# Attention row maxima from 64-query tiles set side by side on the two halves of the rows

## The diff under test

The triangular mask shrinks to 64 columns, the same on both halves of the partitions. The queries of a head are taken as four tiles of 64, numbered 0 to 3. In the late part, tile 3 against keys 64 to 255 goes on rows 0 to 63, and tile 2 against keys 0 to 191 on rows 64 to 127, both in the same 192 columns; the last 64 of them hold both diagonals. In the early part, tile 3 against keys 0 to 63 and tile 0 against keys 0 to 63 share rows 0 to 63, and tile 1 against keys 0 to 127 has rows 64 to 127. So tile 3 has its maximum from two parts. VectorE reduces the early part to two maxima per head, and two new operations per unit join the parts; a constant that is 0 on one half of the rows and -3.0e38 on the other picks which rows take the extra part. The two transposes of the maxima become three products with columns of the identity that put the queries back into order.

```diff
+HP = P // 2
+FAR = -3.0e38
...
-        maskb = sb("maskb", [P, P], BF16)
+        maskb = sb("maskb", [P, HP], BF16)
+        upper = sb("upper", [P, 2])
...
+        mxe = sb("mxe", [P, 2, HU, 2])
+        mxl = sb("mxl", [P, 2, HU])
...
             for m in (ident, identb):
                 pool.affine_select(out=m[:, :], in_=m[:, :], compare_op=ALU.not_equal, fill=1.0, base=0,
                                    pattern=[[-1, P]], channel_multiplier=1).then_inc(s_cst, 1)
-            pool.affine_select(out=maskb[:, :], in_=maskb[:, :], compare_op=ALU.is_ge, fill=BIG, base=0,
-                               pattern=[[-1, P]], channel_multiplier=1).then_inc(s_cst, 1)
+            pool.wait_ge(s_cst, 20)
+            for i in range(2):
+                m = maskb[i * HP:(i + 1) * HP, :]
+                pool.affine_select(out=m, in_=m, compare_op=ALU.is_ge, fill=BIG, base=0,
+                                   pattern=[[-1, HP]], channel_multiplier=1).then_inc(s_cst, 1)
             pool.wait_ge(s_cst, CONSTANTS)
             pool.memset(KP[KQ:P, 0:2, :, :], 1.0).then_inc(s_ones, 1)
             pool.wait_ge(s_ones, 1)
...
             dve.memset(ONES, 1.0)
+            for i in range(2):
+                dve.memset(upper[i * HP:(i + 1) * HP, i:i + 1], 0.0)
+                dve.memset(upper[(1 - i) * HP:(2 - i) * HP, i:i + 1], FAR)
...
                 if unit_ok(v):
                     row_max(v, k + 2, 1)
+                    join_max(k % 2)
...
                 b = kv % 2
                 need(dve, s_p1, v * 4 + (2 * g + 1))
                 need(dve, s_mt, v - 1)
-                m = mx[:, b, :].rearrange("p (t h) -> p t h", t=TT)[:, :, GH * g:GH * (g + 1)]
-                dve.tensor_reduce(m[:, 1, :],
-                                  S1[:, 0:1024].rearrange("p (h q) -> p h q", h=GH), AX, ALU.max).then_inc(s_mx, 1)
+                hs = slice(GH * g, GH * (g + 1))
+                late = S1[:, 0:1024].rearrange("p (b c) -> p b c", b=2)[:, :, 0:6 * HP]
+                dve.tensor_reduce(mxl[:, b, hs].rearrange("p (b h) -> p b h", b=2),
+                                  late.rearrange("p b (h q) -> p b h q", h=2), AX, ALU.max).then_inc(s_mx, 1)
                 need(dve, s_p1, v * 4 + (2 * g + 2))
-                dve.tensor_reduce(m[:, 0, :],
-                                  S1[:, 1024:1536].rearrange("p (h q) -> p h q", h=GH), AX, ALU.max).then_inc(s_mx, 1)
+                dve.tensor_reduce(mxe[:, b, hs, :],
+                                  S1[:, 1024:1536].rearrange("p (h c q) -> p h c q", h=GH, c=2), AX, ALU.max).then_inc(s_mx, 1)
+
+            def join_max(b):
+
+                dve.drain()
+                for t, top in ((0, mxe[:, b, :, 1]), (1, mxl[:, b, :])):
+                    dve.scalar_tensor_tensor(out=mx[:, b, t * HU:(t + 1) * HU], in0=mxe[:, b, :, 0], scalar=upper[:, t:t + 1],
+                                             in1=top, op0=ALU.add, op1=ALU.max).then_inc(s_mj, 1)
 
             expand(0)
             prologue(dve, synth, slot)
...
                 if g == 0:
                     need(pe, s_qp[r], (lap + kv // RING + 1) * 96)
                 need(pe, s_mx, v * 4 + (2 * g - 1))
+                halves = ((0, 3, 1), (1, 2, 0))
                 for hh in range(0, GH, 2):
-                    dst = S1[:, hh * S:(hh + 2) * S].rearrange("p (h q) -> p h q", h=2)[:, :, P:S]
-                    mm(dst, identb[:, :], maskb[:, :].rearrange("p (o k) -> p o k", o=1).to_broadcast([P, 2, P]),
+                    bank = S1[:, hh * S:hh * S + 6 * HP]
+                    mm(bank.rearrange("p (h q) -> p h q", h=2)[:, :, 2 * HP:3 * HP], identb[:, :],
+                       maskb[:, :].rearrange("p (o k) -> p o k", o=1).to_broadcast([P, 2, HP]),
                        start=True, stop=False, skip_group_check=True)
-                for j in range(GH):
-                    h = GH * g + j
-                    ins = mm(S1[:, j * S:(j + 1) * S], QP[0:KQ, r, h, P:S], KP[0:KQ, r, h, :],
-                             start=False, stop=True, skip_group_check=True)
+                    for j in range(2):
+                        for side, q, k0 in halves:
+                            ins = mm(bank[side * HP:(side + 1) * HP, j * 3 * HP:(j + 1) * 3 * HP],
+                                     QP[0:KQ, r, GH * g + hh + j, q * HP:(q + 1) * HP],
+                                     KP[0:KQ, r, GH * g + hh + j, k0 * HP:(k0 + 3) * HP],
+                                     start=False, stop=True, skip_group_check=True)
                 ins.then_inc(s_p1, 1)
 
             def scores_early(v, kv, g):
...
                 if g == 0:
 
                     need(pe, s_ms, v)
-                mm(S1[:, 1024:1536].rearrange("p (h q) -> p h q", h=GH), identb[:, :],
-                   maskb[:, :].rearrange("p (o k) -> p o k", o=1).to_broadcast([P, GH, P]),
+                mm(S1[:, 1024:1536].rearrange("p (h c q) -> p h c q", h=GH, c=2)[:, :, 1, :], identb[:, :],
+                   maskb[:, :].rearrange("p (o k) -> p o k", o=1).to_broadcast([P, GH, HP]),
                    start=True, stop=False, skip_group_check=True)
                 for j in range(GH):
-                    h = GH * g + j
-                    ins = mm(S1[:, 1024 + j * P:1024 + (j + 1) * P], QP[0:KQ, r, h, 0:P], KP[0:KQ, r, h, 0:P],
-                             start=False, stop=True, skip_group_check=True)
+                    h, at = GH * g + j, 1024 + j * P
+                    for side, q, c, width in ((0, 3, 0, 1), (1, 1, 0, 2), (0, 0, 1, 1)):
+                        ins = mm(S1[side * HP:(side + 1) * HP, at + c * HP:at + (c + width) * HP],
+                                 QP[0:KQ, r, h, q * HP:(q + 1) * HP], KP[0:KQ, r, h, 0:width * HP],
+                                 start=False, stop=True, skip_group_check=True)
                 ins.then_inc(s_p1, 1)
 
             def scores_exp(u, k, g):
...
                     scores_exp(u, k, 0)
                 if unit_ok(u + 1):
 
-                    need(pe, s_mx, (u + 2) * 4)
-                    for tt in range(TT):
-                        ins = pe.transpose(S1[0:HU, 1024 + tt * P:1024 + (tt + 1) * P],
-                                           mx[:, (k + 1) % 2, tt * HU:(tt + 1) * HU], ident[:, :])
+                    need(pe, s_mj, (u + 2) * 2)
+                    for at, n_, m0 in ((0, P, 0), (P, HP, HP), (P + HP, HP, 0)):
+                        ins = mm(S1[0:HU, 1024 + at:1024 + at + n_], mx[:, (k + 1) % 2, (at // P) * HU:(at // P + 1) * HU],
+                                 ident[:, m0:m0 + n_], start=True, stop=True, skip_group_check=True)
                     ins.then_inc(s_mt, 1)
                 if unit_ok(v):
                     scores_late(v, k + 2, lap, 0)
```

More of the change, by code:

```diff
@@ L43 @@
 WD_OFF = [0, 3 * LW[0], 3 * (LW[0] + LW[1]), 3 * sum(LW)]
-CONSTANTS = 21
+CONSTANTS = 22
 WD_W = 3 * sum(LW) + LVL[2][0] * LVL[2][1]
@@ L246, in tower @@
         s_mx = sem("s_mx")
+        s_mj = sem("s_mj")
         s_mt = sem("s_mt")
```

## What the kernel has to compute

```
w = jnp.einsum('bhqd,bhkd->bhqk', q, k) / dk
mask = jnp.tril(jnp.ones((S, S), dtype=x.dtype))
w = jax.nn.softmax(w * mask - (1.0 - mask) * NEG_BIG, axis=-1)
a = jnp.einsum('bhqk,bhkd->bhqd', w, v)
```

## Where the time went without the edit

| | |
|---|---|
| median of 3 runs | 595.6 us (593.28 to 597.12) |
| the profiled execution's own time | 596.58 us |
| its span in the trace | 594.8 us |
| PE busy, share of the span | 510.7 us, 86% |
| PEld busy | 425.8 us, 72% |
| DVE busy | 381.4 us, 64% |
| ACT busy | 339.0 us, 57% |
| POOL busy | 333.4 us, 56% |
| chain that ended last, by engine | PE 61%, ACT 15%, DVE 9%, issue 8% |
| granted TensorE clock, mean over the span | 0.948 of full speed |

### Profiler output for the unedited kernel

How to read it: one execution, slowest core, us unless ns; L and a number is a source line. 1 busy time by engine, 2 the same in 40 slices (tenths; PEclk the granted TensorE clock), 3 DMA queues, 4 the chain that set the end, 5 groups by cost and what they waited for, 6 DMA issues and landing times.

```text
span 594.8 us, 13543 instructions
## 1 busy us (share of the span) xinstructions
PE 510.7 (86%) x4494; PEld 425.8 (72%) x4494; DVE 381.4 (64%) x667; ACT 339.0 (57%) x544; POOL 333.4 (56%) x463
## 2 busy tenths in 40 slices
PE   2993888999999999999999997883566789999996
PEld 2692677778777787777877776562466788888885
DVE  6485546667777878777887787563246545665653
ACT  1200233377676776667766774625726558788771
POOL 8020224277777877778777774524365464756760
PEclk9896989999999999999999998987779989999998
DMA  8400023378578676786766855604042334444421
GB/s 247 167 2 0 1 53 63 55 126 129 111 116 128 108 118 112 110 133 107 114 113 106 129 125 104 97 28 169 1 161 90 106 100 144 149 141 159 141 71 36
DMA packets 75347, 62.02 MB, mean 104 GB/s; under 512 B 7296, under 2 KB 70832, under 8 KB 75312
## 3 DMA queue, kind: packets, MB, share of 16 engines
q1 hardware_dynamic: 74464, 61.37, 48.1%
q10 hardware_dynamic: 848, 0.19, 0.2%
HBM read 23.52 MB, written 4.19 MB: 47 GB/s over the span
## 4 chain that ended last, share of the span: by engine, by line
PE 61%; ACT 15%; DVE 9%; issue 8%; POOL 3%; DVEq 2%; ACTq 1%; POOLq 0%
PE PO L1316 6%; PE PM L1201 4%; PE S L1293 4%; PE PM L1396 4%; PE S L1266 4%; PE PM L1203 4%; PE PM L1202 4%; ACT S L823 3%; PE S L1262 3%; PE PO L1228 2%; PE S L1277 2%; PE S L1247 2%; PE S L1282 2%; ACT hN L812 2%; PE S L1297 2%
## 5 line engine op out<-in xcount | busy, mean ns | idle before, releaser
L494 POOL TENSOR_SCALAR_AFFINE_SELECT PT<-PT 128x512 f32<-128x512 f32 x128 | 78.6, 638 | 69.1 <-ACT PT L766 69.1
L766 ACT ACTIVATE PT<-S 128x1536 f32<-128x1536 f32 x64 | 92.7, 1449 | 11.7 <-PE S L1297 10.9
L1064 DVE TENSOR_REDUCE mx<-S 128x4 f32<-128x1024 f32 x64 | 76.8, 1200 | 28.4 <-PE S L1266 28.4
L509 POOL TENSOR_TENSOR wL<-farena,wH 128x1024 fp32r<-128x1024 f32 x16 | 35.3, 2204 | 47.1 <-ACT wH L786 47.1
L1316 PE MATMUL PO<-PT,Va 128*32 128x256 f32 (+1 forms) x1024 | 55.8, 336 | 4.0 <-POOL PT L494 4.0
L452 POOL TENSOR_TENSOR QR<-QF,QB 128x512 f32<-128x512 f32 x32 | 37.1, 1158 | 38.9 <-ACT QB L723 38.6
L1040 DVE RECIPROCAL SC<-SC 128x256 f32<-128x256 f32 x32 | 55.6, 1738 | 0.9 <-DMA SC<-OS 0.8
L1128 DVE TENSOR_TENSOR gL<-S,gH 128x512 fp32r<-128x512 f32 x32 | 22.0, 691 | 52.0 <-ACT gH L827 52.0
L1293 PE MATMUL S<-QK 98*128 98x256 bf16 x256 | 39.6, 278 | 10.4 <-ACT PT L766 10.2
L823 ACT ACTIVATE S<-S,farena 128x256 f32<-128x256 f32 x64 | 25.8, 441 | 39.6 <-PE S L1203 39.6
L1067 DVE TENSOR_REDUCE mx<-S 128x4 f32<-128x512 f32 x64 | 43.5, 679 | 5.4 <-PE S L1282 5.4
(11 more groups left out here) (197 smaller groups left out, 1555.9 us busy)
## 6 DMA issues: line engine op xcount, KB each, us to landing
QK<-QB SPq DMA_DIRECT2D x192, 128.0 KB, 3.9
farena<-in_wx SPq DMA_DIRECT2D x16, 515.0 KB, 3.6
farena<-in_wx SPq DMA_DIRECT2D x16, 512.0 KB, 3.7
hN<-in_x SPq DMA_DIRECT2D x8, 512.0 KB, 9.5
AU<-OS SPq DMA_DIRECT2D x32, 128.0 KB, 3.9
SC<-OS SPq DMA_DIRECT2D x32, 128.0 KB, 3.6
out_h<-farena SPq DMA_DIRECT2D x16, 256.0 KB, 2.2
QK<-mB SPq DMA_DIRECT2D x64, 4.0 KB
```

The source lines that it names most:

```text
L494: pool.affine_select(out=v, in_=v, compare_op=ALU.is_ge, fill=0.0, base=0, pattern=[[0, GH], [1, P]], channel_multiplier=-1).then_inc(s_se ...
L766: nc.scalar.activation(PT[:, g, :], S2[:, :], ACT.Exp, scale=float(D) ** -0.5).then_inc(s_exp, 1)
L1064: dve.tensor_reduce(m[:, 1, :], S1[:, 0:1024].rearrange("p (h q) -> p h q", h=GH), AX, ALU.max).then_inc(s_mx, 1)
```

## Expected

TensorE was taken to set the pace: 64 x 0.19 + 32 x 0.25 = 20 us slower, against -15 us with complete overlap and free issue. Leaning to the first, less a part, it forecast 609 us, range 586 to 630.

## On the chip

Run time went up by 6.3%.

The changed kernel takes 632.87 us (630.47 to 633.53, 4 runs), the kernel before in the same comparison 594.44 us (593.18 to 597.12, 4 runs): a ratio of 1.0633, with a 95% interval of 1.0583 to 1.0683. The profiled execution has a span of 631.8 us. The direction was forecast, but the time lies above the range of 586 to 630 us.

A forecast was written before the change was run, and what follows sets the result against it.

The forecast's parts named there:

- three times a group may add some 0.1 us: TensorE's late and early parts: going between whole array and halves adds some 0.1 us a group, an estimate.
- the prediction's rival for a faster kernel: TensorE's score products: halves overlap completely, weight loads hide, 0.47 us a unit less, 580 us; chance of over 1% faster 0.22.
- 49 ns: Pace per product from the weighted sums, applied to score products: 8 late ones 0.39 us, 12 early ones 0.59 us.
- 0.19 us more a group: Late and early parts: 1.20 us at the weighted sums' pace against 1.11 us before, plus some 0.1 us for width changes.
- 0.25 us more a unit: Turn of the maxima on TensorE: ordinary fp32 products in place of transposes cost 0.25 us more a unit.
- the shorter reduction and the two joining operations: VectorE: reduction from 1,024 to 768 elements and two small joining operations, all taken to be off the path.
- The prediction's 20 us: Whole kernel: 64 groups x 0.19 us plus 32 units x 0.25 us, 20 us slower, only partly kept in the forecast.

## Looking back

### Why the prediction was right in its direction and wrong in its size

**The main cause: changing the width in which TensorE's array works.** The kernel became 38 us slower (594.44 to 632.87 us) mostly because masks over the whole array and score products on halves of it alternate: late and early parts make up 1.44 us of the 2.69 us that one steady image costs more. The prediction said that going between the whole array and its halves "three times a group may add some 0.1 us". It adds about 0.7 us. At the rates of before, the columns of a group would take 0.75 us with complete overlap; they took 1.47 us, with six changes of width, 0.12 us each. The loads show where the time goes: in the kernel before a weight load ran ahead under the product before it (load at 259.35, product at 259.45). In the changed kernel the load after each change of width began only with its own product (268.55 and 268.56), so that 0.10 us of bare load is seen each time. With the two masks of a late part written first, and the same instructions otherwise, the late part fell from 0.89 to 0.67 us and the kernel to 621.22 us. With the masks written on the halves too, so that no change of width is left inside, late and early parts of a group in which they follow each other took 0.92 us together, less than the 1.11 us of before, and the kernel 614.14 us. The Trainium skill, in "TensorEngine Tiling (Array Packing)", section "Key Properties", says that changing the tiling mode, and not just the tile, drains TensorE. The trace agrees, and gives the price here: 0.11 to 0.12 us. The prediction called its 0.1 us an estimate and named no row for it. The trace of before held a hint, the load of the mask behind the weighted sums, which starts with its own product (258.78 and 258.79).

**The halves do overlap, as the prediction's rival for a faster kernel had it.** The prediction doubted that and priced every load and product at 49 ns, from the weighted sums. That step was wrong in the other direction: twelve early products with the step into them took 0.37 us, at most 31 ns each, where the prediction had 0.59 us. Eight late products took 0.33 us where nothing stood between, their price at full overlap. When all eight were put on one half, they took 0.78 us instead of 0.46 us and the kernel 633.18 us instead of 621.22 us. So the 49 ns were no limit of issue. They came from fp32 products, which stream longer (eight of 256 columns on the whole array took 1.87 us), and that would explain them. The prediction of 0.19 us more a group came from two errors of opposite sign; 0.36 us was measured. The direction came out by luck: with the products at full overlap and the 0.1 us for goings over kept, a group would have come to 0.85 us against 1.11 us, and the forecast to 64 x -0.26 + 8, about 9 us faster.

**The turn of the maxima: the products about right, the changes of width left out.** The prediction had 0.25 us more a unit for three ordinary fp32 products in place of two transposes. It was 0.41 us. Of this 0.09 us stands at the entry: the ordinary products with weights of 8 columns are once more a change of width, which the transposes of the same 8 columns were not. The other 0.33 us hold the products and the step out to the mask, whose load began with its product (273.29 and 273.30). If that step costs 0.09 us too, the products themselves cost 0.24 us more, what the prediction said. With the two transposes put back alone the kernel took 624.02 us. Why transposes make no such change is not shown.

**VectorE was not off the path.** The prediction took the shorter reduction and the two joining operations to be free. The late reduction did fall, from 1.20 to 0.94 us; what that gave was not run by itself. But the joining stands ahead of the addition of the attention output to the image rows, and TensorE waits for that addition: 6.3 us instead of 2.9 us for ten images, in the stretch from 100 to 430 us. When the joining was moved behind that addition, together with masks on the halves and the two transposes, the wait was 2.9 us again and the kernel took 598.42 us, 0.4% above before. With the masks written on the halves alone it had been 12.0 us. What the moved joining gives by itself was not run.

**The sum.** A steady image costs 2.69 us more by the starts of its transposes; 2.57 us of it were read as 0.92 us in late parts, 0.52 us in early parts, 0.82 us in the two turns and 0.31 us in the wait. The prediction's 20 us, of which it kept 13, would have been 64 x 0.36 + 32 x 0.41 + 16 x 0.31 = 41 us with these sizes. The measured 38 us are less because the first images, while the pipeline fills, lost hardly anything.

### What to carry to other kernels

Products of half width side by side paid here only where everything near them in TensorE's queue had the same width (0.92 us against 1.11 us a group): group them, and write masks or other starting values in the same width, since each change of width bared a load of some 0.1 us. Parts that stand alone between products on the whole array pay it on both sides; in this kernel they ate up the gain, and the best version measured, 598.42 us, is no faster than before. Count changes of width as a term of their own, from the distance between starts around an existing one, and do not read a rate of issue out of products that stream longer than that. A small operation on an engine with time to spare may still cost, if it stands ahead of work that the busy engine waits for.

### What the runs showed that was not expected

With products of the same half put next to each other in the program, products still began in pairs: with four on one half and then four on the other, two began within 0.02 us and four within 0.14 us, and the kernel's time was 623.75 us against 621.22 us with the sides alternating, no difference that the runs can tell. All eight on one half began one after another, 0.08 us apart, and took 0.78 us. So the pairs were most likely of both halves, and not of neighbours in the program; the trace does not name the half of a product, and how the engine came to pair them is not shown.

The joining operations, 128 x 8 elements, took 0.21 us or, at the most, 0.98 us in the changed kernel. The timelines of VectorE and of GpSimd in the changed kernel (start, duration):

```profile
280.51 0.78 DVE L1088 SCALAR_TENSOR_TENSOR mx<-mxe,upper 128x8 f32<-128x8 f32 x1
281.21 0.77 DVE L1088 SCALAR_TENSOR_TENSOR mx<-mxe,upper,mxl 128x8 f32<-128x8 f32 x1
```

```profile
280.11 1.16 POOL L467 TENSOR_TENSOR QB<-QR,QB 128x512 bf16<-128x512 f32 x1
281.22 1.41 POOL L486 TENSOR_TENSOR hN<-hN,bp_sb 128x256 f32 x2
```

The first ends at 281.29, just after GpSimd's subtraction (281.27). The second begins together with the first of GpSimd's two additions (281.21 and 281.22), and ends at 281.98, just after that addition (281.95). This holds throughout: 29 of the 32 first operations began during that subtraction, and all ended 0.02 to 0.03 us after it; the other three, with GpSimd idle, took 0.23 us. The second operation took 0.76 to 0.77 us in the 13 joinings where such an addition began beside it, and 0.21 to 0.22 us in the other 19. The Trainium skill, in "SBUF — State Buffer", section "Who interferes with whom", says that a VectorE instruction with two inputs from SBUF contends with a GpSimd instruction that reads SBUF, through ports that only one of them can hold at a time. The trace agrees: 0.77 us against 0.21 us for the same small operation.
